# Attention products turned round: values stationary in 32-column groups, sums repeated on each head's rows, in a fused cross-attention and FFN kernel

## The edit

`products` keeps 32 columns of the values as the stationary operand (one head's 8 columns at one of four slots, zeros elsewhere; VW is now 32 and LEAD 24) and lets the probabilities move, so that the output stands with the model's columns on the partitions. Each of four groups of 32 output partitions gathers four heads; a second set of matmuls with ones in place of the values gives each head's sum on its 8 rows. The reciprocal is taken of all 128x128 sums, and the product with it is the stationary operand of `out_proj`, with no transposition. `scores` and `scores_T` read `q_res` and `k_res` directly, every second group of heads in one half; the negated maxima go into `q_res`. The attention loops are unrolled on all engines. The statistics of the third layernorm follow from those of the second by arithmetic on GpSimd. Order around these steps changes: products of a batch in one go, `residual` two steps behind, first FFN unit between the last two halves of products.

```diff
+        v_z = sb("v_z", [P, LEAD + B * H * VW])
+        one_z = sb("one_z", [P, LEAD + VW])
...
-            def products(t, c, h, at=None, between=None):
...
-                    last = nc.tensor.matmul(ps_o[h][:, VW * i:VW * i + WIN], prob[h][:, head % 2, head // 2 % 4, :],
-                                            v_res[:, both(t, c), VW * head:VW * head + WIN], start=True, stop=True)
+            def products(b, h):
...
+                for what in range(2):
+                    for j in range(2):
+                        s = 2 * h + j
+                        for c in range(GROUPS):
+                            r = slice(VW * c, VW * c + VW)
+                            o = (ps_o, ps_den)[what][u][r, :]
+                            at = LEAD + VW * (H * b + SLOTS * c + s) - DK * s
+                            w = v_z[:, at:at + VW] if what == 0 else one_z[:, LEAD - DK * s:LEAD - DK * s + VW]
+                            last = nc.tensor.matmul(o, w, prob[h][:, j, c, :], start=(what == 0 and s == 0),
+                                                    stop=(s == SLOTS - 1), skip_group_check=True)
...
-            def out_T(t, c):
...
-                nc.tensor.transpose(ps_oT, o_n[c % 2][:, :], id_sb).then_inc(oT_done, 1)
...
-                        last = nc.tensor.matmul(banks[:, j, i, :], q_st[u][rows64(j), 4 * h + i, :],
-                                                k_st[u][rows64(j), 4 * h + i, :], start=True, stop=True)
+                        last = nc.tensor.matmul(banks[:, j, i, :], q_res[rows64(j), 2 * i + h, b, :],
+                                                k_res[rows64(j), 2 * i + h, b, :], start=True, stop=True)
...
-            def stack_copy(t, c, h):
...
-            def norm(t, c):
...
-                nc.vector.reciprocal(rden[:, :, :], acc[:, :, :, DK]).then_inc(rden_done, 1)
...
+            def inverse(b):
                 dve.wait_ge(av_done, 2 * b + 2)
+                nc.vector.reciprocal(rden[b % 2][:, :], ps_den[b % 2]).then_inc(rden_done, 1)
+
+            def norm(b):
                 dve.wait_ge(rden_done, b + 1)
+                after(dve, op_done, b - 1)
+                nc.vector.tensor_tensor(o_T[b % 2][:, :], ps_o[b % 2], rden[b % 2][:, :], ALU.mult)\
+                    .then_inc(oT_sb, 1)
...
-                with eng.Fori(1, B // 2 - 1) as t:
...
-            nc.gpsimd.memset(v_res[:, 0:HALF, :], 1.0).then_inc(filled_v, 1)
+            fill_v(0)
```

More of the change, by code:

```diff
@@ L38 @@
 Q_SEG_PART = (0, 0, 0, 1, 1, 2)
-VW = DK + 1
-WIN = 128
-VCOLS = H * VW + WIN - VW
+VW = 32
+LEAD = VW - DK
+SLOTS, GROUPS = 4, 4
 HALF = 4
@@ L96, in build @@
         prob = [sb(f"prob{h}", [P, 2, G // 2, S]) for h in range(2)]
-        rden = sb("rden", [P, 2, H // 2])
-        o_n = [sb(f"o_n{u}", [P, D]) for u in range(2)]
+        rden = [sb(f"rden{u}", [P, S]) for u in range(2)]
         o_T = [sb(f"o_T{u}", [P, S]) for u in range(2)]
         stats2 = [sb(f"stats2{u}", [P, 6]) for u in range(2)]
-        mv2 = [sb(f"mv2{u}", [P, 2]) for u in range(2)]
-        rs2 = [sb(f"rs2{u}", [P, 4, 1]) for u in range(2)]
+        mv2 = sb("mv2", [P, B, 2])
+        rs2 = sb("rs2", [P, 4, B])
         xf = [sb(f"xf{u}", [P, D]) for u in range(2)]
         xf_T = sb("xf_T", [P, B * S])
-        stats3 = sb("stats3", [P, B, 6])
-        mv3 = sb("mv3", [P, B, 2])
-        rs3 = sb("rs3", [P, 2, B])
+        rs3 = sb("rs3", [P, 4, B])
         xf_hi = sb("xf_hi", [P, B * S], F32R)
@@ L125, in build @@
         ps_t = ps[:, 2:4, :].rearrange("p j (g n) -> p j g n", n=S)
-        ps_o = [ps[:, 4 + h, :] for h in range(2)]
+        ps_o = [ps[:, 4 + u, 0:S] for u in range(2)]
+        ps_den = [ps[:, 4 + u, S:2 * S] for u in range(2)]
+        ps_op = [ps[:, 4 + u, 2 * S:3 * S] for u in range(2)]
         ps_a, ps_b = ps[:, 6, :], ps[:, 7, :]
@@ L160, in build @@
             sem(n) for n in ("s_done", "max_done", "nmh_done", "nm_done", "nmT_done", "nmT_sb"))
[L161 to L165, removed]
+        t_done, p_done, av_done, rden_done, oT_sb = (
+            sem(n) for n in ("t_done", "p_done", "av_done", "rden_done", "oT_sb"))
+        op_done, x1_done, st2_done, mv2_done, rstd2_done, xf_done = (
+            sem(n) for n in ("op_done", "x1_done", "st2_done", "mv2_done", "rstd2_done", "xf_done"))
         xT_done, xT_sb, xhi_done, xlo_done = sem("xT_done"), sem("xT_sb"), sem("xhi_done"), sem("xlo_done")
@@ L182, in after @@
         def after(eng, s, n):
-            if not isinstance(n, int) or n > 0:
+            if n > 0:
                 eng.wait_ge(s, n)
[L189 to L196, removed]
-                with eng.Fori(1, B // 2 - 1) as t:
[L198 to L205, removed]
+        GATE_STEPS, GATE_EXP = 11, 4
         @block.sync
@@ L241, in _, with rows @@
                      (POOL_HI, POOL_MID))
[L243 to L247, removed]
+            def rows(b):
+                sp.wait_ge(nmT_sb, b + 1)
+                sp.dma_start(q_res[6:P:32, :, b, :], nm_T[b % 2][:, :]).then_inc(row_in[b % 2], 16)
             sp.dma_start(w2_raw[:, :, :, :].rearrange("p e f n -> p e (f n)"),
@@ L252, in _ @@
                      POOL_K1, wants=(0, 1))
-            rows(0, 0)
+            rows(0)
             segments(k_part, k_res, K_SEG_PART, 1, hi_done[2], mid_done[2], lo_done[2], filled_k, stack_k[1],
@@ L257, in _ @@
                      wants=(0,))
-            rows(0, 1)
+            rows(1)
             segments(q_part, q_res, Q_SEG_PART, 1, hi_done[3], mid_done[3], lo_done[3], filled_q, stack_q[1],
                      wants=(1, 2))
[L262 to L265, removed]
+            for b in range(2, B):
+                rows(b)
             for ch in range(CH):
@@ L355, in split2, with root2, root3, x_lo @@
             def split2(e):
-                a = bass.ds(e, 1)
-                split(w2_hi[:, a, :, :], w2_lo[:, a, :, :], w2_raw[:, a, :, :], e + (E + 1), w2_done)
+                split(w2_hi[:, e, :, :], w2_lo[:, e, :, :], w2_raw[:, e, :, :], e + (E + 1), w2_done)
+            def root2(b):
+                pool.wait_ge(mv2_done, b + 1)
+                w = rs2[:, :, b:b + 1]
+                chained(inv_root(w, mv2[:, b, 1:2]))
+                chained(nc.gpsimd.tensor_tensor(w[:, 2, :], mv2[:, b, 0:1], consts[:, 2, 0:1], ALU.mult))
+                nc.gpsimd.tensor_tensor(w[:, 3, :], w[:, 2, :], w[:, 1, :], ALU.mult).then_inc(rstd2_done, 1)
+            def root3(ch):
+                a = slice(CB * ch, CB * (ch + 1))
+                pool.wait_ge(rstd2_done, CB * (ch + 1))
+                chained(nc.gpsimd.tensor_tensor(rs3[:, 2, a], mv2[:, a, 1], rs2[:, 1, a], ALU.mult))
+                chained(nc.gpsimd.tensor_tensor(rs3[:, 3, a], rs3[:, 2, a], rs2[:, 1, a], ALU.mult))
+                inv_root(rs3[:, :, a], rs3[:, 3, a]).then_inc(rstd3_done, 1)
+            def x_lo(b):
+                pool.wait_ge(xT_sb, b + 1)
+                a = slice(S * b, S * b + S)
+                nc.gpsimd.tensor_tensor(xf_lo[:, a], xf_T[:, a], xf_hi[:, a], ALU.subtract).then_inc(xlo_done, 1)
             pool.wait_ge(w1_in, 16)
@@ L362, in _ @@
             pool.wait_ge(w2_in, 16)
[L363 to L386, removed]
@@ L399, in _ @@
[L399 to L410, removed]
-            split2(E - 1)
-            root2(last, 0)
-            x_lo(last, -1)
@@ L414, in _ @@
[L414 to L423, removed]
+            split2(0)
+            for b in range(2, B):
+                split2(b - 1)
+                root2(b - 2)
+                if b >= 3:
+                    x_lo(b - 3)
+                if b == CB + 1:
+                    root3(0)
+            split2(E - 1)
@@ L424, in add_up @@
+            root2(B - 2)
+            x_lo(B - 3)
+            root2(B - 1)
+            root3(1)
+            x_lo(B - 2)
+            x_lo(B - 1)
+            def add_up(k):
+                u, ch = k % 2, k // E
                 pool.wait_ge(yw_done, k + 1)
@@ L427, in _ @@
             pool.wait_ge(filled_y, 1)
[L428 to L434, removed]
+            for k in range(UNITS - 2):
+                add_up(k)
         @block.scalar
@@ L538, in gelu, with high @@
                 nc.scalar.activation(h_sb[u][:, :, :], ps[:, 2 * u:2 * u + 2, :], ACT.Gelu).then_inc(gelu_done, 1)
-            def high(k, u, v):
+            def high(k):
                 act.wait_ge(gelu_done, k + 1)
                 after(act, f2_done, k + 1 - PARTS)
-                nc.scalar.activation(h_hi[v][:, :, :], h_sb[u][:, :, :], ACT.Copy).then_inc(hhi_done, 1)
-            gelu(0, 0)
-            high(0, 0, 0)
-            x_T(last, 0)
-            gelu(1, 1)
-            second_norm(last, 1)
-            high(1, 1, 1)
-            x_T(last, 1)
-            for k in range(2, 4):
-                gelu(k, k % 2)
-                high(k, k % 2, k % PARTS)
-            exp_gate(1)
-            nc.scalar.activation(warm[:, :], consts[:, 0, 0:1], ACT.Gelu).then_inc(warm_done, 1)
```

(212 more changed lines are left out.)

276 lines of the change are left out of this document (78 added, 198 removed).

## The computation

```python
def reference(x, ctx_1024, ...):
    x = x + xattn(layernorm(x), ctx_1024, ctx_1024, Wq, bq, Wk, bk, Wv, bv, Wo, bo)
    x = x + ffn(layernorm(x), ln_gamma, ln_beta, gate_w, w1, w2)
    return x
# xattn: H = 16 heads, Dk = 8
    scores = einsum('bhqd,bhkd->bhqk', q, k) / sqrt(Dk)
    attn = softmax(scores, axis=-1)
    out = einsum('bhqk,bhkd->bhqd', attn, v)
    return out.reshape(B, S, D) @ Wo + bo
# ffn: E = 8 experts, K = 2, F = 256; layernorm again, with gamma and beta, for the gate only
    rw, sel = top_k(softmax(rn @ gate_w.T), K)
    comb = sum(one_hot(sel, E) * rw[..., None], axis=1)
    h = gelu(einsum('nc,efc->enf', xf, w1), approximate=False)
    y = einsum('enf,ecf->enc', h, w2)
    out = einsum('enc,ne->nc', y, comb)
```

## Where the time went without the edit

| | |
|---|---|
| median of 3 executions | 147.48 us (146.45 to 147.74) |
| span of the profiled execution, first to last instruction | 144.6 us |
| TensorE (PE) busy | 116.6 us, 81% of the span |
| VectorE (DVE) busy | 108.8 us, 75% |
| GpSimd (POOL) busy | 79.1 us, 55% |
| ScalarE (ACT) busy | 70.3 us, 49% |
| chain that ended last | PE 57%, DVE 27%, ACT 7%, issue 4% |
| the costliest line on that chain | L950, the matmul of `products`: 22% |
| granted TensorE clock | 1.00 of full speed but from 20 to 40 us (0.56 and 0.59) and in the last stretch (0.97) |

### Its profile

How to read it: one execution, slowest core, us unless ns; L and a number is a source line. 1 busy time by engine, 2 the same in 40 slices (tenths; PEclk the granted TensorE clock), 3 DMA queues, 4 the chain that set the end, 5 groups by cost and what they waited for, 6 DMA issues and landing times.

```text
span 144.6 us, 2707 instructions
## 1 busy us (share of the span) xinstructions
PE 116.6 (81%) x828; PEld 91.0 (63%) x828; DVE 108.8 (75%) x228; ACT 70.3 (49%) x107; POOL 79.1 (55%) x116
## 2 busy tenths in 40 slices
PE   0449423733999999999999989999898899999790
PEld 0117312222988888887889878776585588888480
DVE  4595899999858786787844774679599992995812
ACT  4033330206153544445465466999976568659100
POOL 6646799997000616345273741973565593994800
PEclk9999995555799999999999999999999999999999
DMA  4799998023400000000000000444400004444202
GB/s 124 211 349 232 224 294 190 0 68 79 118 2 0 7 0 5 5 2 2 0 5 0 2 5 16 146 143 142 138 0 0 0 9 145 145 145 145 73 0 75
DMA packets 9466, 11.73 MB, mean 81 GB/s; under 512 B 1040, under 2 KB 8016, under 8 KB 9456
## 3 DMA queue, kind: packets, MB, share of 16 engines
q1 hardware_dynamic: 9216, 10.95, 26.3%
q0 software_dynamic: 240, 0.66, 1.9%
HBM read 7.84 MB, written 0.56 MB: 58 GB/s over the span
## 4 chain that ended last, share of the span: by engine, by line
PE 57%; DVE 27%; ACT 7%; issue 4%; DMA 2%; POOL 1%; DVEq 0%; ACTq 0%
PE ps L950 22%; PE ps L1046 10%; PE ps L1033 10%; DVE xn L580 4%; DVE mx L637 3%; DVE h_lo L820 3%; DVE k_st L611 3%; PE ps L1054 2%; PE ps L926 2%; DMA x_all<-in_x 2%; ACT rest L538 2%; PE ps L913 2%; DVE q_st L612 2%; ACT h_hi L544 1%; PE ps L869 1%
## 5 line engine op out<-in xcount | busy, mean ns | idle before, releaser
L950 PE MATMUL ps<-v_res,prob 128*128 128x128 f32 (+1 forms) x256 | 36.9, 290 | 0.0
L426 POOL TENSOR_TENSOR y_T<-y_w,y_T 128x512 f32<-128x512 f32 x14 | 27.6, 1970 | 14.8 <-DVE y_w L829 14.0
L950 PEld LDWEIGHTS ps<-v_res,prob 128*128 128x128 f32 x256 | 31.9, 197 | 2.2 <-issue 0.2
L820 DVE TENSOR_TENSOR h_lo<-rest,h_hi 128x1024 fp32r<-128x1024 f32 x16 | 22.3, 1391 | 4.7 <-ACT h_hi L544 4.6
L469 ACT ACTIVATE prob<-ps 128x1024 f32<-128x1024 f32 x16 | 16.4, 1023 | 18.7 <-PE ps L926 18.5
L308 POOL TENSOR_TENSOR rs<-mv,consts 128x1 f32<-128x1 f32 (+2 forms) x13 | 2.6, 201 | 35.2 <-DVE mv L680 33.1
L538 ACT ACTIVATE rest<-ps 128x1024 f32<-128x1024 f32 x16 | 16.4, 1022 | 8.2 <-PE ps L1033 6.0
L637 DVE TENSOR_REDUCE mx<-ps 128x8 f32<-128x1024 f32 x16 | 19.4, 1216 | 0.6 <-PE ps L913 0.6
L544 ACT ACTIVATE h_hi<-rest 128x1024 fp32r<-128x1024 f32 x16 | 17.0, 1060 | 0.6
L1046 PE MATMUL ps<-h_hi,w_hi 128*128 128x512 f32 x32 | 13.2, 413 | 2.3 <-issue 2.3
L829 DVE TENSOR_TENSOR y_w<-ps,k_res 128x512 f32<-128x512 f32 x16 | 11.0, 685 | 4.3 <-DMA k_res<-comb_T_dram 2.6
(11 more groups left out here) (110 smaller groups left out, 197.5 us busy)
## 6 DMA issues: line engine op xcount, KB each, us to landing
k_res<-comb_T_dram SPq DMA_DIRECT2D x8, 512.0 KB, 3.7
q_res<-q_part SPq DMA_DIRECT2D x10, 128.0 KB, 2.7
k_res<-k_part SPq DMA_DIRECT2D x9, 128.0 KB, 4.3
w_raw<-in_w1T SPq DMA_DIRECT2D x1, 1024.0 KB, 9.9
w_raw<-in_w2T SPq DMA_DIRECT2D x1, 1024.0 KB, 7.6
x_all<-in_x SPq DMA_DIRECT2D x2, 256.0 KB, 4.4
ctx_T<-in_ctxT SPq DMA_DIRECT2D x2, 256.0 KB, 4.9
out<-x_all SPq DMA_DIRECT2D x4, 128.0 KB, 1.9
```

Source lines behind the costliest of these rows:

```text
L426: nc.gpsimd.tensor_tensor(y_T[:, ch, :], y_w[u][:, :], y_T[:, ch, :], ALU.add).then_inc(yT_done, 1)
L820: nc.vector.tensor_tensor(h_lo[v][:, :, :], h_sb[u][:, :, :], h_hi[v][:, :, :], ALU.subtract)\
L950: last = nc.tensor.matmul(ps_o[h][:, VW * i:VW * i + WIN], prob[h][:, head % 2, head // 2 % 4, :], v_res[:, both(t, c), VW * head:VW * hea ...
```

## Measured

New time over old: 0.9635, so faster.

The changed kernel takes 142.08 us (median of 4 executions, 141.18 to 144.34) against 147.3 us (146.45 to 147.74): a ratio of 0.9635, 95% interval 0.9581 to 0.9688. The execution of 144.34 us was a slow one, and the ratio leaves it out. The profiled execution took 141.85 us, its span is 140.0 us (144.6 before).

The account below looks back on a forecast made before the run. The prediction took TensorE to bound the kernel from 40 to 80 us, with VectorE the limit afterwards. Seven shorter batches (9 us) and earlier first products (1.5 us), FFN unchanged, summed to 10.5 us less: 137 us, range 131 to 143.

Parts of the forecast that it names:

- Passes over four column groups: Attention products on TensorE: 64 passes a batch start some 35 ns apart and take 2.2 us.
- A reciprocal of 128 columns: VectorE in attention: the reciprocal grows from 16 to 128 columns and takes about 1.0 us.
- The rival: Attention products: column groups run one after another, each batch grows 3.5 us, kernel about 173 us; slower by over 1%: 0.09.
- A batch was to take 5.0 to 5.3 us: Attention: VectorE becomes the limit, TensorE needs about 4.5 us; seven batches at 1.3 us less give 9 us.
- Without the stack copies the first products were to come 1.5 us sooner: Ahead of the first products: 8 stack copies at about 0.3 us leave VectorE's path; larger values fill gives some back.
- the sum: Whole kernel: the predicted gains add up to 10.5 us less.
- the two terms together: Attention and the stretch ahead of it: 9 us from seven batches and 1.5 us before the first products.
- the FFN stage stays as it is: FFN behind attention: its time was taken as unchanged by the change.

## Review

### Why the prediction was right in direction and range, with a gain twice too large

The forecast was 137 us, 10.5 us less, in a range of 131 to 143; measured were 142.1 us, 5.2 us less. The range had no term for what went wrong, and the time lies 0.9 us inside its upper end: that it held is in part luck.

**Main cause of the outcome.** Four groups of 32 columns of TensorE's array work at the same time. With them a batch of attention takes 4.98 us instead of 6.5; with three quarters of the same passes sent to one group, it took 8.6 us and the kernel 171.0 us. (That group's passes then also all add into the same rows of PSUM; no run separates the two.) The stretch from the first product to the first matmul of the FFN's second layer fell from 55.5 to 45.0 us; the FFN behind it gave 7.2 us back. The unrolling of the loops, done alone in the kernel before, brought nothing (147.7 against 147.4 us). No run shows what the dropped stack copies are worth: by the kernel before they cost VectorE some 1.2 us a batch (an estimate from 5.0 us for 16 of them), and with the 4.4 to 4.6 us that it is busy in a batch now, it would need 5.6 us or more. The Trainium skill, page "TensorEngine Tiling (Array Packing)", section Key Properties, has tiles execute matmuls independently and in parallel; this trace agrees, with passes 29 ns apart over four groups and 0.11 us apart in one.

**Steps that held.** Passes over four column groups were to start 35 ns apart: measured 29. A reciprocal of 128 columns was to take 1.0 us: measured 0.93. The rival, column groups working one after another and a kernel of about 173 us, did not come; with 48 of the 64 passes in one group the kernel took 171.0 us, so its price was if anything too low.

**Numbers that came out for other reasons.** A batch was to take 5.0 to 5.3 us, with VectorE as the limit: measured 4.98, but VectorE was busy 9.24 and 8.82 us in two stretches of two batches (9.96 and 9.98 us), waited 0.4 us for scores in some batches, and the chain of a whole batch (50.80 to 55.78 us) holds no piece of it, only TensorE and ScalarE's exponential. VectorE's work was sized nearly right; that it is the limit isn't shown. Without the stack copies the first products were to come 1.5 us sooner: measured 1.3, but the profiles of kernels that do the same there differ by 2.7 us (33.8 to 36.5), so this can't be told from chance. The eight copies there had been priced at 0.3 us each, from copies of later batches; on the chain of the kernel before they took 6.0 us. In the changed kernel TensorE's first scores wait in that place for a DMA of the query parts (5.5 us on the chain), which the sum didn't have. By the first matmul of the FFN's second layer the two terms together were to give 10.5 us: measured 11.8; from the first product on 10.5, where the forecast had 9.

**The step that failed** was "the FFN stage stays as it is". It took 60.2 us instead of 53.0. The change moves VectorE's gate steps for the second half of the rows one or two units of the FFN later, while TensorE's transposition of the weights stays after unit 6. TensorE stood 4.1 us before it (0.5 us in the kernel before), then worked for 3.2 us at a granted clock of 0.50, the lower of its two levels (1.2 GHz), with six matmuls 0.43 us apart instead of 0.23. Behind that the weights' copy and their way through DRAM took another 6.6 us until the second half could be weighed. With these gate steps and the copy moved earlier, and nothing else changed, the transposition waited 0.5 us, the clock stayed at 1.00, and the kernel took 137.4 us: 10.0 us less than before the change, close to the sum of the forecast (the copy then stands one unit earlier than in the kernel before). Its FFN took 54.8 us; of the remaining 1.8 us TensorE stood 1.3 us behind ScalarE, which waited 1.2 us for the gate's logits, and no run took that wait away.

**Two waits, one behind the other.** With the copy alone moved earlier the kernel took 141.4 us, with the transposition alone moved later 141.7 us, as if neither mattered. In their one profiled execution each, the FFN took 58.1 and 57.3 us against 60.2: gains of 2.1 and 2.9 us, and 5.4 us with the gate steps and the copy moved. With the copy alone TensorE's stall of 4.1 us stayed and took back 2.9 of the 5.0 us by which the second half was weighed sooner; with the transposition alone the wait for the DMA, 5.2 us, stayed. Untouched, the FFN took between 58.4 and 60.2 us in three profiles, and three slower executions of the kernel with the late transposition had lower clocks and no trace, so what each wait is worth alone stays open.

The full difference of the two kernels (not the excerpt) has the moved units, and the trace of the kernel before had its chain go through the gate steps to that transposition (107.0 to 113.6 us) and VectorE wait 2.6 us for the weights' DMA behind it; the forecast priced the stage that the change aims at and took the next one over unread.

### What to carry to other kernels

When a stage gets shorter, read the one behind it too: the side chain there (here a small gate, its transposition and a trip through DRAM) was placed for the old timing, and an engine that works in program order stands wherever one step of it comes too late. Measure an edit to a late stage by marks inside the trace: here the stretch ahead of the first product varied by 2.7 us between executions, and single repairs worth 2 to 3 us in the FFN were lost in the medians. Small matmuls whose outputs lie in different groups of 32 partitions need not alternate between the groups (four passes of a group in a row cost nothing here), but all four groups must get their share.

### What the runs showed of the hardware that was not expected

- Passes need not alternate between the column groups: with four passes of a group in a row 16 passes still began within 0.46 us. In the run with most passes in one group, three passes of the sums, taken to be those to other groups, began at 54.67 us, ahead of an earlier one to the busy group at 54.77. The Trainium skill, page "TensorE: Matmul & The Clock Gate", section The mechanism, says that matmuls start and end in the order of the program; the recorded starts of this run differ from that.
- One gap of 4.1 us without a matmul in the FFN cost more than itself: behind it six matmuls took 2.61 us instead of 1.41. The Trainium skill, page "TensorE: Matmul & The Clock Gate", section What's actually happening, has a clock gate that falls to 1.2 GHz in idleness; the granted clock agrees (1.00 ahead of the gap, 0.50 for 3.2 us behind it).
- The comparison of 128x256 in the gate (L616) took 0.42 us at 72.80 us, while GpSimd was idle, and 1.52 us at 99.50 us, while GpSimd added 128x512 elements (98.53 to 100.74): it ended 0.28 us after GpSimd did. The step at L622, 1.49 us from 103.59, ended 0.29 us after GpSimd's next addition. No run took GpSimd's work away there, so that its part in this is only suggested.
